# Moving the second token chunk's chain in between the first chunk's experts, with earlier maxima and reordered weight loads

### Which function is being tuned?

```python
x = x + tanh(g_xattn[0]) * gamma * attention(_layernorm(x), ctx)   # 8 heads of 8 channels; scores 256 x 256 per head, softmax, values
x = x + tanh(g_ffn[0]) * bitlinear(gelu(bitlinear(_layernorm(x), w1)), w2)
# bitlinear: rows normed and rounded to 8 bits by their largest entry; w rounded to -1, 0, 1 times mean(|w|)
x = x + tanh(g_xattn[1]) * (_layernorm(_layernorm(x) + summary) * gamma1 + beta1)   # summary: decayed mean of ctx through W_in, W_out
h = _layernorm(x)
rw, sel = top_k(softmax(h @ Wg.T), 2)             # 2 of 8 experts
for k in range(2):                                # rank-32 pieces A1,B1,A3,B3,A2,B2 are the selected expert's
    x2 = silu(h @ W1.T + (h @ A1.T) @ B1.T) * (h @ W3.T + (h @ A3.T) @ B3.T)        # 896 wide
    out += rw[k] * (x2 @ W2.T + (x2 @ A2.T) @ B2.T)
x = x + tanh(g_ffn[1]) * out
```

### What was edited?

- The attention's scores for the maxima run 14 pairs ahead (12 before), the maxima are turned 6 pairs ahead (4), the first turn ahead of its pair's step.
- The load of w1 waits for the first maxima transfer and stands behind the third tile's pack; W2 and A2 wait for the third and fourth transfer.
- The absolute sums of w1 and w2 are taken at exponentials 11 and 18 (5 and 17), summed over partitions together; the ternary weights follow later. The high halves of W2, B2, A2 go from ScalarE to GpSimd, the low halves of W2 and B2 into the first chunk's chain.
- The second chunk's centering, first rates, maximum and factors go ahead of the first chunk's experts; its quantized products and norms move one step or more earlier among the experts, its routing and A products among the first chunk's back products. For that `a_hi`, `a_lo`, `am`, `sil`, `gated` move into the memory of `probs`, `m_hi`, `m_lo` and a second set of masks get memory of their own, and the second chunk's A products get other banks.

The diff, cut to its core:

```diff
-LEAD = 12
-MAXIMA_LEAD = 4
+LEAD = 14
+MAXIMA_LEAD = 6
...
             load_values(0)
-            load("w1")
             load_pack(sp, 2, range(6))
             for k in (1, 0):
                 store_parts(3, k)
+            sp.wait_ge(sem("neg_in0"), 16)
+            load("w1")
             load_values(1)
             load("w2")
...
             sp.wait_ge(sem("s2_head"), PER_TILE)
+            sp.wait_ge(sem("neg_in0"), 32)
             load("W2")
             sp.wait_ge(sem("s2_head"), 2 * PER_TILE)
+            sp.wait_ge(sem("neg_in1"), 32)
             load("A2")
...
-                    if i in (5, 17):
-                        absolute_sum((i - 5) // 12)
+                    if i in (11, 18):
+                        absolute_sum((i - 11) // 7)
...
-                    if at == PER_TILE - 6 and m + 1 < TILES:
+                    if at == PER_TILE - 10 and m + 1 < TILES:
                         copy_maxima(m + 1)
...
-                if T in (1, 2):
-                    pe.wait_ge(prep("wsum"), T)
-                    nc.tensor.matmul(s2[:, place, 480:481], t["ones"][:, :], t["part"][:, T - 1:T],
+                if T == 2:
+                    pe.wait_ge(prep("wsum"), 2)
+                    nc.tensor.matmul(s2[:, place, 480:482], t["ones"][:, :], t["part"][:, :],
                                      start=True, stop=True).then_inc(prep("total_ps"), 1)
-                if T == 2:
                     t["sums_in"](s2[:, place, 64:64 + 2 * NB])
...
+                    if n + MAXIMA_LEAD == 0:
+                        turn_maxima(0)
                     if n < PAIRS:
                         step(n)
-                    if (n + MAXIMA_LEAD) % HEADS == 0 and 0 <= (n + MAXIMA_LEAD) // HEADS < TILES:
+                    if (n + MAXIMA_LEAD) % HEADS == 0 and 0 < (n + MAXIMA_LEAD) // HEADS < TILES:
                         turn_maxima((n + MAXIMA_LEAD) // HEADS)
...
 # GpSimd
             def experts_chunk(c, e):
+                if e is not None:
+                    begin_rounded(e)
                 need(pool, "spread", c, 6)
                 weigh(c, 0)
...
-                    if e is not None and s in (3, 4):
-                        hidden_rounded(e, s - 3)
+                    if e is not None and s in (2, 3):
+                        hidden_rounded(e, s - 2)
+                    if e is not None and s == 5:
+                        rate_and_shift(e, 2)
+                    if e is not None and s == 6:
+                        rate(e, 3)
                     weigh(c, 2 * s)
-                    if e is not None and s == 1:
-                        begin_rate(e)
-                        begin_rounded(e)
...
 # VectorE
+            def second_chunk_between(s, at):
+                if at == 0:
+                    if s in (2, 3):
+                        hidden_scaled(1, s - 2)
+                elif at == 1:
+                    if s == 4:
+                        first_factors(1)
+                    if s == 5:
+                        for j in range(CT):
+                            add_first(1, j)
+                        stats(lambda j: xrow(1, j), 1, 2)
+                    if s == 6:
+                        plus_summary(1)
+                        stats(lambda j: d4s[1][:, j, :], 1, 3)
+                elif s == 6:
+                    block_scaled(1)
...
+                if c == 0:
+                    masked(c, range(4), 0)
+                    begin_max(e)
+                    begin_factors(e)
+                    masked(c, range(4), 1)
+                else:
+                    masked(c, range(4), 1)
+                gate(c, 0)
                 if e is not None:
-                    begin_max(e)
-                gate(c, 0)
+                    rounded(e)
...
 # TensorE
             def experts_chunk(c, e):
-                if c > 0:
-                    a_products(c)
                 first(c, 0)
+                if c == 0:
+                    spread(c, range(4, 6))
                 for s in range(1, FT):
                     first(c, s)
-                    if e is not None and s == 2:
+                    if e is not None:
+                        if s == 3:
+                            turn_hidden(e, 0)
+                        if s in (4, 5):
+                            second_product(e, s - 4)
+                        if s == 4:
+                            turn_hidden(e, 1)
+                    second(c, s - 1)
+                    if e is not None and s == 1:
                         turn_xq(e)
-                    second(c, s - 1)
-                    if e is not None:
-                        if s == 2:
-                            for j in range(CT):
-                                up(e, j)
-                        if s in (4, 5):
-                            turn_hidden(e, s - 4)
-                        if s in (5, 6):
-                            second_product(e, s - 5)
+                        for j in range(CT):
+                            up(e, j)
                 second(c, FT - 1)
                 if c == 0:
                     low_ready("A2", "W2", "B2")
-                for fs in (range(FT - 2), (FT - 2,), (FT - 1,)):
+                for q in range(3):
+                    back(c, q, range(FT - 2))
+                if e is not None:
+                    turn_z(e)
+                for f in (FT - 2, FT - 1):
                     for q in range(3):
-                        back(c, q, fs)
+                        back(c, q, (f,))
+                if e is not None:
+                    route(e)
                 back(c, 3, range(FT))
+                if e is not None:
+                    a_products(e, range(2))
                 down(c, 0)
...
```

More of the change, by code:

```diff
@@ L14 @@
 from contextlib import ExitStack
+import itertools
 import struct
@@ L362, in gpsimd @@
             t["high_half"](pool, "B3")
+            for n in HIGH_POOL[6:]:
+                t["high_half"](pool, n)
         def scalar(act):
@@ L704, in tokens @@
         h, hr = sb("h", [P, 2, F1]), t["hr"]
-        loaded = sb("loaded", [P, 1])
+        loaded = sb("loaded", [P, 8])
+        tables = itertools.count()
         junk, hq = t["junk"], t["hq"]
@@ L808, in tokens @@
         t["decayed"] = decayed
[L811 to L816, removed]
         def low_half(eng, ops, n):
[L820 to L823, removed]
+            eng.wait_ge(prep("high_pool"), HIGH_POOL.index(n) + 1)
             ops.tensor_tensor(t[n + "_lo"], nat[n][:, :, :], t[n + "_hi"], ALU.subtract).then_inc(prep("low_dve"), 1)
@@ L975, in _ @@
             rate(0, 4)
+            begin_rate(1)
             one_hot(0)
@@ L1006, in a_high, with spread @@
                     need(act, "a_masked", c, 0)
[L1007 to L1014, removed]
+                nc.scalar.copy(a_hi[:, q, :], a_bank(c, q)).then_inc(sem("a_hi"), 1)
+            def spread(c, vs):
+                if 4 in vs:
+                    need(act, "mixed", c, 0)
+                for v in vs:
                     need(act, "spread_ps", c, v + 1)
-                    dst = mask[:, v, :] if v < 4 else rw_rows[:, v - 4, :]
+                    dst = masks[c][:, v, :] if v < 4 else rw_rows[:, v - 4, :]
                     nc.scalar.copy(dst, Y[:, 3 * (v % 2), 0:N]).then_inc(sem("spread"), 1)
@@ L1026, in load_table @@
             def load_table(function):
-                nc.scalar.activation(loaded[:, :], t["tanh"][:, 0:1], function)
+                k = next(tables)
+                nc.scalar.activation(loaded[:, k:k + 1], t["tanh"][:, 0:1], function)
             def gelu(c, j):
@@ L1118, in experts_chunk @@
                     silu(c, 2 * s - 1)
-                    if e is not None and s == 2:
[L1120 to L1123, removed]
+                    if e is not None and s == 4:
                         hidden_turned(e, 1)
                     silu(c, 2 * s)
-                    if e is not None and s == 2:
+                    if e is not None and s == 1:
+                        x_turned(e)
+                        load_table(ACT.Gelu)
                         for j in range(CT):
                             gelu(e, j)
-                    if e is not None and s in (3, 4):
-                        square(e, s - 3)
+                        load_table(ACT.Silu)
+                    if e is not None and s in (2, 3):
+                        square(e, s - 2)
+                    if e is not None and s == 3:
+                        hidden_turned(e, 0)
                     if s >= 2:
                         high(c, s - 2)
+                    if e is not None and s == 5:
+                        normed(e, 1, "xm")
                 silu(c, 2 * FT - 1)
@@ L1141, in experts_chunk @@
                     gap_exponential(e)
-                    spread(e)
+                    a_high(e, 0)
+                    a_high(e, 1)
+                    spread(e, range(2))
+                    a_high(e, 2)
+                    a_high(e, 3)
+                    spread(e, range(2, 6))
```

(99 more changed lines are left out.)

94 lines of the change are left out of this document (45 added, 49 removed).

### What does the profiler show before the change?

How to read it: one execution, slowest core, us unless ns; L and a number is a source line. 1 busy time by engine, 2 the same in 40 slices (tenths; PEclk the granted TensorE clock), 3 DMA queues, 4 the chain that set the end, 5 groups by cost and what they waited for, 6 DMA issues and landing times.

```text
span 261.3 us, 4345 instructions; the slowest of 8 cores (253.9 to 261.3 us)
## 1 busy us (share of the span) xinstructions
PE 191.9 (73%) x1582; PEld 128.7 (49%) x1582; DVE 166.0 (64%) x383; ACT 108.4 (41%) x218; POOL 96.7 (37%) x146
## 2 busy tenths in 40 slices
PE   0065318757388998791969949789939699999995
PEld 0050003323125332461646737578827458888884
DVE  5879818758349774767776134998774635354651
ACT  8110019674553479891145129534233044232400
POOL 5568610190553021225110522696631102555500
PEclk9999999999957799868595979999986959999999
DMA  5374999995720001200000000000000010000001
GB/s 151 100 211 129 261 291 233 329 283 172 207 93 0 3 3 26 67 0 0 1 0 3 0 3 1 0 3 1 3 0 0 0 40 3 0 3 1 4 0 40
DMA packets 13091, 17.39 MB, mean 67 GB/s; under 512 B 2109, under 2 KB 8830, under 8 KB 13070
## 3 DMA queue, kind: packets, MB, share of 16 engines
q1 hardware_dynamic: 12654, 16.67, 22.4%
q10 hardware_dynamic: 416, 0.46, 0.7%
HBM read 14.89 MB, written 2.16 MB: 65 GB/s over the span
## 4 chain that ended last, share of the span: by engine, by line
PE 44%; DVE 13%; POOL 13%; issue 12%; DMA 11%; ACT 6%; SPq 1%; POOLq 0%; DVEq 0%; ACTq 0%
PE bank L1586 25%; DMA pack<-neg_rows 8%; PE bank L544 5%; PE bank L606 5%; ACT probs L449 2%; POOL first L895 2%; POOL first L901 2%; PE bank L640 2%; DVE st L1183 1%; DMA pack<-parts_scratch 1%; POOL early L922 1%; DMA rows<-in_rows_dram 1%; PE bank L1751 1%; POOL first L890 1%; PE bank L633 1%
## 5 line engine op out<-in xcount | busy, mean ns | idle before, releaser
L519 DVE TENSOR_REDUCE neg_max<-bank 128x4 f32<-128x1024 f32 x32 | 38.2, 1221 | 21.7 <-PE bank L544 21.4
L449 ACT ACTIVATE probs<-bank 128x512 f32<-128x512 f32 x64 | 35.2, 599 | 31.6 <-PE bank L544 30.3
L544 PE MATMUL bank<-pack 64*128 64x256 bf16 x256 | 27.5, 331 | 26.4 <-DMA pack<-neg_rows 11.9
L1586 PE MATMUL bank<-first,halves 128*128 128x256 bf16 x336 | 41.7, 282 | 0.0
L1586 PEld LDWEIGHTS bank<-first,halves 128*128 128x128 bf16 x336 | 34.1, 102 | 4.9
L544 PEld LDWEIGHTS bank<-pack 64*128 64x128 bf16 x256 | 10.7, 104 | 48.1 <-DMA pack<-neg_rows 13.4
L1586 PE MATMUL bank<-early,halves 128*128 128x256 bf16 x216 | 30.5, 295 | 3.3 <-DVE first L1205 2.9
L1205 DVE TENSOR_TENSOR first<-first,bank 128x256 f32<-128x256 f32 x28 | 11.6, 418 | 24.1 <-ACT first L991 10.3
L1586 PEld LDWEIGHTS bank<-early,halves 128*128 128x128 bf16 x216 | 21.2, 105 | 10.6 <-DVE first L1205 4.8
L890 POOL TENSOR_TENSOR first<-first,early 128x256 f32<-128x256 f32 x14 | 12.3, 876 | 36.7 <-DVE first L1205 24.4
L991 ACT ACTIVATE first<-bank 128x256 f32<-128x256 f32 x28 | 10.6, 383 | 35.9 <-PE bank L1586 35.7
(11 more groups left out here) (219 smaller groups left out, 313.1 us busy)
## 6 DMA issues: line engine op xcount, KB each, us to landing
pack<-parts_scratch SPq DMA_DIRECT2D x21, 128.0 KB, 3.8
first<-in_L_ffn_w_dram SPq DMA_DIRECT2D x8, 256.0 KB, 5.4
first<-in_L_ffn_W_dram SPq DMA_DIRECT2D x8, 224.0 KB, 5.0
spare<-in_L_ffn_B_dram SPq DMA_DIRECT2D x8, 224.0 KB, 6.4
parts_scratch<-early SPq DMA_DIRECT2D x8, 192.0 KB, 3.9
rows<-in_rows_dram SPq DMA_DIRECT2D x4, 256.0 KB, 4.3
pack<-in_L_ffn_W_dram SPq DMA_DIRECT2D x3, 256.0 KB, 10.8
pack<-in_L_ffn_A_dram SPq DMA_DIRECT2D x3, 256.0 KB, 4.8
```

Of the source, the lines that this page charges most:

```text
L449: nc.scalar.activation(probs[:, i % PROBS, :, :].rearrange("p a q -> p (a q)"), s2[:, place_of_head[i] % 3, :], ACT.Exp, scale=SCALE).then ...
L519: nc.vector.tensor_reduce(neg_max[:, T % 2, :, h, :, 0], s1[:, 2 * (n % 2):2 * (n % 2) + 2, :].rearrange("p b (m l) -> p b m l", m=2), AX. ...
L544: return nc.tensor.matmul(out, pack[rows, T, side, h, k * P:(k + 1) * P], pack[rows, T, 1 - side, h, :], start=True, stop=True)
L1586: last = mm(out, lhs[a], rhs[b], start=start and i == k == 0, stop=stop and 3 * i + k == n - 1, skip_group_check=True)
```

### How fast was the old version?

| | |
|---|---|
| time, median of 3 runs | 263.65 us (262.83 to 266.04) |
| the profiled execution's own time | 263.09 us |
| its span, slowest core | 261.3 us (cores 253.9 to 261.3) |
| TensorE busy | 191.9 us (73%) |
| VectorE / ScalarE / GpSimd busy | 166.0 / 108.4 / 96.7 us |
| chain that ended last | PE 44%, DVE 13%, GpSimd 13%, issue 12%, DMA 11%, ACT 6% |

### What did the forecast say?

The prediction took two stretches with an idling TensorE, the attention's maxima waits and the second chunk's token chain, to set the end. 263.65 - 8 - 11 = 244.65, about 245 us, between 236 and 257.

### What happened to the run time?

Faster: a run takes 6.2% less time than it did.

| | before | after |
|---|---|---|
| time, median of 4 runs | 263.24 us (262.12 to 266.04) | 247.04 us (246.37 to 248.46) |
| ratio to before, 95% interval | 1 | 0.9377 (0.9289 to 0.9464) |
| the profiled execution's own time | 263.09 us | 248.46 us |
| spans of the cores | 253.9 to 261.3 us | 241.1 to 246.7 us |
| TensorE busy, slowest core | 191.9 us (73%) | 189.7 us (77%) |

The account below looks back on a forecast made before the run.

Parts of the forecast that it names:

- front term: Attention: TensorE stands 11.9 us in three waits for maxima; moving w1 and turning maxima earlier was booked at 8 us.
- 11 us off the second chunk's chain: Second chunk's token chain, 150 to 218 us: half of 22.6 us of idle time and low clock booked as gain.
- The two waits that the forecast named: Second chunk's chain: TensorE idle 4.4 us for xq and 4.2 us for the masked products, both attacked by the new order.
- 22.6 us of idle time and low clock: 150 to 218 us: 14.1 us of TensorE idle plus 8.5 us for granted clocks of 0.89, 0.91 and 0.79.
- case for the other side: Gates held 2 us in each of six steps, exponentials 6 us by later w2: 18 us back, about 270 us; slower: 0.04.

### Why was the prediction right, and where its front term was mis-sized?

Forecast: 245 us, range 236 to 257, with 8 us off the attention and 11 us off the second chunk's chain. Measured: 247.04 us, 16.2 us less than before.

**The main cause: the second chunk's chain, once half beside and half behind the first chunk's experts, now runs beside them.** Measured over the eight cores of one execution each, the time from the first product of the experts to the end fell from 124.0 to 111.9 us: 12 us (on the slowest cores 10.3, from 123.8 to 113.5). It stayed at 111.7 us with the front of the change undone, that is with the attention's leads, the load order and the weight sums as before, when the kernel took 252.84 us. On the slowest cores, in the stretch with both chunks, TensorE idles 8.0 us instead of 14.4, and the same products take 60.8 instead of 64.8 us, at a granted clock of 0.93 instead of 0.86: with the idle time went part of the time at the lower clock. The two waits that the forecast named, 4.4 us for the second chunk's rounded rows and 4.2 us for the masked products, are gone; 2.7 us for its last normed rows and 0.7 us for its turned rows came in their place.

Why only half of the idle time went is another matter, and there the forecast was partly lucky. It booked 11 us as half of 22.6 us of idle time and low clock, because every step of the second chunk between two gates would delay a gate. The gates did not become later: TensorE waits 3.2 us for them now and 3.1 us before, and the 2 us per step of its case for the other side did not come. The 8.0 us that stay are those same gate waits, the 2.7 and 0.7 us above and 1.3 us with no cause in the profile. The 22.6 us were also too much: the low clock was counted over whole stretches, with their idle time in them. Counted over TensorE's busy time of 10.22, 29.36 and 14.36 us it is 6.8 and not 8.5 us, and half of all would have been about 10.4 us.

**The step that was mis-sized: 8 us for the attention, with nothing put down for what the first chunk's chain behind it might lose.** By itself the front did what was said of it: put alone into the kernel before, it brought 264.37 us to 256.06, 8.3 us. On top of the second chunk's new order it was worth less, 5 to 6 us (252.84 to 247.04 us, or 0.957 to 0.938 of the kernel before timed beside each). In the full change the waits for maxima transfers went from 11.9 to 1.9 us on the slowest core, and the last maxima came 6.8 us earlier (78.9 to 72.0, median of the cores), but the experts started only 3.7 us earlier; with the front alone they started 7.1 us earlier. What was lost lies between the last maxima and the rounding of the first chunk's rows, which grew from 17.8 to 22.3 us. Two causes share it:

- The front itself: alone it makes that stretch 20.1 us. GpSimd makes the ternary weights right ahead of B1's high half, so VectorE's low half of B1 started 1.8 us late on the slowest core. It then took 3.48 us beside GpSimd's high half of B3, where it took 2.02 on the slowest core before; but on five of the eight cores it had met that half before the change too.
- The high halves of W2, B2 and A2, which the change moves from ScalarE to GpSimd, into the very stretch in which VectorE makes its low halves: with these and without the front the stretch is 20.2 us. VectorE's instructions of 0.49 and 5.16 us took 1.32 and 6.62 us on the slowest core; the second took 6.6 to 7.0 us on all eight and had taken 5.16 on all eight before.

Either cause alone left the experts' start where the last maxima put it, within 0.4 us; together they did not (medians of the cores, one execution each). That fits the order of TensorE's list: before, on six of the eight cores, it came to turn the rounded rows only 3.4 us after a rounding of 1.0 us had begun, so some delay was free; with both causes six of the eight cores show TensorE waiting 2.7 to 3.9 us for these rows. With the three high halves back on ScalarE, and the low halves of W2 and B2 back among the experts, the stretch was 20.2 us, 0.49 and 5.16 us were back, and the experts started 4.4 us earlier; how much of this each of the two moves gave was not tried. The kernel then took 245.45 us, as 2.8 us came back behind the gates.

What the traces show of that meeting: VectorE's low half of B1 began at 74.92 us beside a GpSimd instruction that ended at about 76.5, and from there on it took 1.9 us, to 78.40, near its usual 2.0; GpSimd's next one began at 76.51 and took 1.6 us from 78.4 on, to 79.96, near its usual 1.7. These times fit two engines that take turns. The Trainium skill, in "SBUF — State Buffer", section "Who interferes with whom", says that a VectorE instruction with two inputs in SBUF contends with a GpSimd instruction that reads SBUF, and that the shared port pair is an exclusive lock. By that rule the trace agrees: both engines' instructions stretched, by 1.5 and 1.8 us. A low half is such an instruction, and a high half reads SBUF; so the clash could have been read from the diff, and its price, 2.3 us on VectorE for the three moved halves, is what the rows give.

**The front's gain hung on the order of the loads.** With the longer leads kept but w1, W2 and A2 loaded as before, the kernel took 252.17 us, about what it took with the whole front undone. The first maxima transfer then lasted 8.3 us and the third 13.3 us, where the full change has at most 4.0 and 7.3 us before the next load is issued. The Trainium skill's "DMA: Bandwidth & Descriptors", section "Issuing engines are not separate DMA queues", says that transfers of different engines interleave on the same 16 DMA engines. These rows agree: the transfers go out from ScalarE's queue, and SyncE's weight loads slowed them. A longer lead alone does not cover that.

**The other side** was put at 270 us, with exponentials held 6 us by the later w2. On the slowest core TensorE waited 2.0 and 1.8 us behind ScalarE's two weight sums, of 1.9 us each, and w2's came without a wait for its load.

Sum by what was measured: 12.0 us in the experts and 3.7 us at their start make 15.7 us over the cores of one execution each; on the slowest cores 10.3 and 4.3 make 14.6. Between the medians of the kernels it is 16.2 us.

### What carries over to other kernels?

When work moves to an engine that has time, look at what its neighbour does in that stretch: GpSimd was nearly idle there (1.7 of 17.6 us), but its new work slowed VectorE, which was on the path, by 2.3 us. Two small delays on one path need not add up from the first: here the experts started no later for either alone (2.3 and 2.4 us), and 3 us later for both. A short transfer that something waits for needs the bulk loads held back behind it: a lead of six pairs alone still left a wait of 5.2 us behind a transfer of 13.3 us. A chain of small steps can be spread between the steps of another chunk's products at little cost in gate waits (3.2 for 3.1 us here), and TensorE's clock was higher as well (0.93 for 0.86).

### What did the runs show of the hardware?

- A maxima transfer of 16 KB took at most 4.0 us with w1 held back behind it and 8.3 us with w1 issued ahead; a later one at most 7.3 us with W2 held back and 13.3 us with W2 ahead. The cores of one execution differ more with the loads ahead: the last maxima ended between 69.7 and 80.4 us on the eight cores with the load order undone, and between 69.0 and 73.9 us in the full change.
- VectorE's and GpSimd's instructions on 128 x 1792 elements took 2.02 and 1.68 us apart, and 3.48 and 3.45 us together.
- A short idle stretch was paid again in the clock. In the full change TensorE waited 2.7 and 0.7 us around the turning of the first chunk's rounded rows; the first quantized layer behind it (eight products, and the first of the value products) ran at a granted clock of 0.50, the lower level of 1.2 GHz. Stretches of the slowest core after (length; busy PE, PEld, DVE, ACT, POOL; PE clock; DMA share, GB/s):

```profile
94.59:98.53 3.94, 2.16 (x16) 0.70 (x17) 3.94 (x5) 1.69 (x3) 0.99 (x1) 0.50 0.43 106
98.53:102.10 3.57, 3.57 (x12) 1.09 (x16) 2.24 (x2) 1.99 (x3) 0.00 (x0) 0.50 0.04 12
```

The same layer in the kernel before, without that wait:

```profile
103.65:105.55 1.90, 1.90 (x16) 0.77 (x16) 1.57 (x1) 1.88 (x3) 0.00 (x0) 1.00 0.40 104
```

The eight products took 3.57 us after and 1.90 us before. The other cores bear it out: in the full change the six cores that waited 2.7 us or more for the rounded rows needed 3.57 us for the eight products (two of them 3.2 us for seven), and the two that did not wait for them needed 1.89 us.
